# The order of two TensorE steps in an attention: queries of a later tile and the transposes of y

**Profiler page.** One profiled execution on the slowest core, in us unless ns is written; L12 is line 12 of the kernel. 1 busy time (PEld: TensorE's weight loads), 2 busy tenths in 40 slices (PEclk: granted clock), 3 DMA queues, 4 the chain that ended last, 5 costly groups with the idle time before them and its releaser, 6 DMA issues. The chain is left out here.

```text
span 1437.8 us, 21248 instructions
## 1 busy us (share of the span) xinstructions
PE 1075.8 (75%) x5980; PEld 842.5 (59%) x5981; DVE 970.3 (67%) x1769; ACT 647.4 (45%) x1054; POOL 739.0 (51%) x712
## 2 busy tenths in 40 slices
PE   0164673999978378898999999976556839999775
PEld 0022563999957265565565656533235729999664
DVE  5736542555568616999999999999655524555575
ACT  0211311555522138878777777764112215555321
POOL 2330774000067428898798898895416750000585
PEclk9996786999987689999999999999687779999877
DMA  7462322444433100000000000000231224444344
GB/s 267 148 210 95 136 91 88 122 141 139 121 95 101 57 2 4 3 2 4 2 4 4 2 4 2 2 2 2 66 154 70 94 80 124 144 134 130 103 139 139
DMA packets 90006, 116.05 MB, mean 81 GB/s; under 512 B 16464, under 2 KB 80720, under 8 KB 89040
## 3 DMA queue, kind: packets, MB, share of 16 engines
q1 hardware_dynamic: 65360, 68.90, 15.1%
q0 software_dynamic: 12288, 33.57, 7.3%
q10 hardware_dynamic: 12288, 12.74, 2.7%
HBM read 57.30 MB, written 56.89 MB: 79 GB/s over the span
## 5 line engine op out<-in xcount | busy, mean ns | idle before, releaser
L1552 POOL TENSOR_TENSOR at_feat<-at_feat,at_p 128x1024 f32<-128x1024 f32 x132 | 250.7, 1904 | 54.5 <-DVE at_p L1493 39.4
L1146 PE MATMUL at_psS<-at_feat,at_tri 128*128 128x512 f32 x528 | 249.3, 598 | 15.6 <-DVE at_prod L1398 15.0
L1398 DVE TENSOR_TENSOR at_prod<-at_psS,at_qs 128x1024 f32<-128x1024 f32 x132 | 159.7, 1210 | 7.9 <-PE at_psS L1146 7.8
L1414 DVE TENSOR_REDUCE at_y<-at_prod 128x64 f32<-128x1024 f32 x132 | 159.3, 1207 | 0.1
L1146 PEld LDWEIGHTS at_psS<-at_feat,at_tri 128*128 128x128 f32 x528 | 94.3, 190 | 95.4 <-issue 92.9
L1562 POOL TENSOR_TENSOR at_turns<-at_kvs,theta_turns 128x1024 f32<-128x1024 f32 x66 | 130.3, 1975 | 9.5 <-ACT at_kvs L1302 9.5
L1271 ACT ACTIVATE at_psA<-at_turns 128x512 f32<-128x512 f32 x132 | 79.1, 599 | 76.8 <-DVE at_turns L1406 75.7
L1168 PE MATMUL at_psW<-wchi,at_xh 128*128 128x288 f32 x264 | 83.4, 316 | 34.5 <-ACT at_qs L1264 31.9
L1406 DVE SCALAR_TENSOR_TENSOR at_turns<-at_psA,at_turns 128x512 f32<-128x512 f32 x132 | 89.7, 679 | 12.3 <-ACT at_psA L1271 12.3
L1168 PEld LDWEIGHTS at_psW<-wchi,at_xh 128*128 128x128 f32 x264 | 51.3, 194 | 58.8 <-issue 57.0
L804 POOL MEMSET f2c_idle<- 1x2 f32 x1 | 0.1, 89 | 164.3 <-POOLq L892 164.3
(11 more groups left out here) (416 smaller groups left out, 3329.6 us busy)
## 6 DMA issues: line engine op xcount, KB each, us to landing
slots_x<-f1r_zeros ACTq DMA_DIRECT2D x13, 768.0 KB, 10.7
f1e_xs<-slots_x SPq DMA_DIRECT2D x39, 256.0 KB, 2.8
slots_y<-f1e_out SPq DMA_DIRECT2D x39, 256.0 KB, 2.2
f2e_xs<-slots_x SPq DMA_DIRECT2D x39, 256.0 KB, 2.7
slots_y<-f2e_out SPq DMA_DIRECT2D x39, 256.0 KB, 2.2
x_all<-in_x SPq DMA_DIRECT2D x8, 512.0 KB, 13.1
out_x<-x_all SPq DMA_DIRECT2D x8, 512.0 KB, 3.2
f1r_w2raw<-in_w2t SPq DMA_DIRECT2D x10, 256.0 KB, 6.5
```

What stands on the lines that cost most here:

```text
L1146: ins = pe.matmul(psS[j % 2][:, i * GN:(i + 1) * GN], tri1[:, :], feat[n % 2][:, j * PCOLS + i * GN:j * PCOLS + (i + 1) * GN], start=True, ...
L1398: v.tensor_tensor(shape(prod[j][:, :]), shape(psS[j % 2][:, :]), q.unsqueeze(2).to_broadcast([P, 2, REP, HM]), ALU.mult).then_inc(prod_don ...
L1414: v.tensor_reduce(y[n % 2][:, j * HM:(j + 1) * HM], prod[j][:, :].rearrange("p (c g m) -> p g c m", c=2, m=M), AX.XY, ALU.add).then_inc(su ...
L1552: g.tensor_tensor(f, f, w, ALU.mult).then_inc(v_ready, 1)
```

**Timings so far.**

| what | value |
|---|---|
| device time, median of 3 (range) | 1444.1 us (1438.6 to 1445.67) |
| profiled execution, its own time | 1439.53 us |
| its span in the trace | 1437.8 us |
| busy over the span: TensorE matmul | 1075.8 us (75%) |
| VectorE | 970.3 us (67%) |
| GpSimd | 739.0 us (51%) |
| ScalarE | 647.4 us (45%) |

**Computes.**

```
z = x @ W_in                              # 256 memory, 32 score, 512 query columns
z_mem = causal depthwise conv, 4 taps (z[..., :288]);  q = z[..., 288:]
p_w = exp(clip(score_scale * s_raw, -20, 20) + log_tw)   # one weight per token and head, 32 heads
phi = k_val[..., None] * theta            # 32 x 8 x 8 phases per token
den    = cumsum(p_w, axis=1)
num_re = cumsum(p_w * cos(phi), axis=1);  num_im = cumsum(p_w * sin(phi), axis=1)
s_re, s_im = num_re / den, num_im / den
out_re = sum(s_re * qr + s_im * qi, -1);  out_im = sum(s_im * qr - s_re * qi, -1)
y = silu(out_re * norm * W_re + out_im * norm * W_im)
x = x + y @ W_out
```

**Modification.** In TensorE's loop the query projection of tile n+4 is issued ahead of the transposes of y of tile n-1; it was issued behind them. No instruction is added or removed, and the other engines' programs stay as they are. The two steps write different PSUM banks (at_psW and at_psV). Iterations 1 to 28 hold both of them.

```
                     transposes(n)
                     weights_sum(n)
                     sums(n, 3)
+                    project_queries(n + 4)
                     turn_out(n, n - 1)
-                    project_queries(n + 4)
```

**Predicted.** The prediction took TensorE's wait for the query copy, once per tile, to bound the kernel, with the delay reaching VectorE. Growth of 28 x 0.9 = 25 us, less about 1 us of slack, led to 1468 us, range 1448 to 1482 us.

**Outcome.** Slower: a run takes 1.7% more time than it did.

| | before | after |
|---|---|---|
| device time, median (range), 6 runs each | 1439.26 us (1438.52 to 1445.67) | 1465.17 us (1464.1 to 1468.44) |
| ratio after to before, 95% interval | | 1.0172 (1.0149 to 1.0195) |
| span of the profiled execution | 1437.8 us | 1464.1 us |

The account below looks back on a forecast made before the run.

Parts of the forecast that it names:

- this wait binds: Attention, ahead of the memory projection: TensorE's one large wait, 0.9 us per tile, lasts until ScalarE has copied the queries.
- the queries no longer cover the chain behind the transposes: Attention, per tile: some 1.5 us of query matmuls move ahead of the transposes, so the query copy comes 1.0 us later.
- TensorE has no slack although VectorE is nearly always busy: Attention: VectorE is busy 137 of 140 us, yet TensorE hardly has slack, so the delay reaches VectorE through the sums.
- The growth of the wait: Iterations 1 to 28: TensorE's wait for the query copy grows to about 1.8 us per tile, 28 x 0.9 = 25 us.
- 1 us coming back from slack: Between TensorE and VectorE: one-time slack gives back about 1 us of the loss.
- The rival: Attention: slack per tile is larger, ScalarE catches up, few idle VectorE microseconds are won, 1441 us; within 0.5% given 0.15.

**Why the prediction was right in its result, and which terms missed.**

The main cause of the 1.7% is one wait. The memory projection and the query projection write one PSUM bank, at_psW; the next memory projection cannot start until ScalarE has copied the queries out, and ScalarE reaches that copy only behind the high part of the transposed y, a sine and a cosine. Transposing y later pushes the copy later. TensorE's wait for it grew from 31.9 to 52.1 us over the kernel, by 20.2 us, and the span by 26.3, from 1437.8 to 1464.1 us.

- **That this wait binds, and that the queries no longer cover the chain behind the transposes,** was right, and is shown from both sides. In one tile TensorE resumed 3.28 us behind the start of the high copy, as before (3.27), but the sums alone stood between, and it waited 1.60 us in place of 0.71. With the order of before and only the query copy one activation (0.60 us) later, the wait was 51.5 us and the kernel 1.0163 of before, as slow as with the change (1.0172). With the changed order and the copy moved ahead of sine and cosine, the wait was 3.4 us and the kernel 0.9975 of before; the order of before with the same copy gave 0.9966. Without the wait the order of the two steps makes no difference that these intervals can tell.
- **That TensorE has no slack although VectorE is nearly always busy** was right. VectorE, busy 137.20 of 140 us before, was busy 129.54 in the same stretch after, and its wait for the sums rose from 7.8 to 30.2 us. In one tile VectorE waited 1.04 us for the sums where it had waited 0.31, so the delay reached it.
- **The growth of the wait, 28 times 0.9 us = 25 us, was too large a term,** in both factors. It measured 20.2 us, in 25 waits of 0.81 us more each. Of the 28 iterations that hold both steps only 25 are followed by one that still projects the memory of a tile (the last of the 33 tiles is projected in iteration 26), and only there can TensorE wait for the copy. The prediction had each wait ending near 1.8 us. Twenty ended at 1.60 to 1.70 us and five, where ScalarE also normalises a tile of x, at 2.09 or 2.24. Before, one wait of four was already 1.41 to 1.47 us, because ScalarE was late through VectorE, and could grow by only 0.2.
- **A term was missing: TensorE's granted clock.** In the iterations with the change it fell to half its rate, 1.2 from 2.4 GHz, for some microseconds in four tiles that had no such fall before (one fall near the end of the attention is in both kernels, and one more there in the changed one cost nothing: the last 91.4 us of the attention are as long as before). A tile with such a fall took 16.21 to 16.30 us where its like without one took 14.63, 1.6 us more; by that four of them make an estimate of 6.5 us. Over the 25 tiles that end in the waits that grew, TensorE was busy 5.2 us longer for the same matmuls.
- **The sum came close partly by luck.** Over these 25 tiles the changed kernel took 23.4 us more: 20.2 of copy waits, 5.2 of slower matmuls, less 2.1 where TensorE waited less for GpSimd (the prediction had 1 us coming back from slack). Another 3.3 us of the 26.3 arose ahead of the first changed iteration: 1.7 ahead of the attention and 1.5 in a tile where the clock fell behind a wait of 1.94 us, while before, the same wait in the same tile was followed by the full clock. No run shows whether the change has a part in these. The prediction's 25 - 1 = 24 us was added to 1444.1 us, the median of three executions; the median of six is 1439.26. So the forecast rise was 24 us against 25.9 measured, and 1468 us lay near 1465.17, with one term too large, one missing and a base 5 us too high.
- **The rival, that ScalarE catches up and only VectorE's few idle microseconds are won,** did not come true for the full move, but it has a core. With half of the query matmuls moved, the kernel took 1.0029 of before and the wait grew by 5.0 us only: ScalarE was busy with an earlier activation when the transposes were done, and in one tile the high copy started 0.97 us behind the transposes' start before, 0.41 with half of the matmuls moved and 0.42 with all: about the first 0.5 us of the move is hidden.

The falls of the clock look like this in the timeline of the changed kernel, memory projection, 675 us (start, length):

```profile
675.34 0.37 PE L1168 MATMUL at_psW<-wchi,at_xh 128*128 128x288 f32 x1 [2.24 <-ACT at_qs L1264]
675.55 0.29 PE L1168 MATMUL at_psW<-wchi,at_xl 128*128 128x288 f32 x1
...
675.94 0.38 PE L1168 MATMUL at_psW<-wchi,at_xl 128*128 128x288 f32 x1
676.11 0.44 PE L1168 MATMUL at_psW<-wclo,at_xh 128*128 128x288 f32 x1
676.35 0.44 PE L1168 MATMUL at_psW<-wchi,at_xh 128*128 128x288 f32 x1
...
677.79 2.69 PE L1146 MATMUL at_psS<-at_feat,at_tri 128*128 128x512 f32 x4
```

TensorE waits 2.24 us, resumes at full rate, and 0.6 us later the same matmul takes 0.44 in place of 0.29 us and starts come 0.24 in place of 0.13 us apart. The Trainium skill, "TensorE: Matmul & The Clock Gate", section "HAM oscillation — how this bites in real kernels", says of a kernel whose short batches of matmuls alternate with longer waits, for DMA, that each wait throttles the engine again and the next batch starts slow. The trace agrees in part: of the 25 waits of the changed iterations four of the five longest (2.09 to 2.24 us) were followed by a slow tile and none of the 20 of 1.60 to 1.70 us was. But the slow matmuls began some 0.3 to 1.1 us behind the restart and not at it, and one of the five waits had none.

The Trainium skill, "Perfetto Trace Analysis", section "Optimizing Tensor Performance", advises independent groups of matmuls to rotate through different PSUM banks so that emptying one overlaps the next group. The trace agrees on what it costs not to: all of the 52.1 us are TensorE waiting for the one bank of both projections to be emptied. A second bank for them was not tried; emptying the one sooner was, and took that wait to 3.4 us.

**What to carry to other kernels.**

Where two groups of matmuls share a PSUM bank, follow the chain that empties it backwards through the other engine's program: here it begins at a small transpose on the same TensorE, and what stands between that transpose and the reuse of the bank is cover. A swap that adds no work still loses about the cover that it takes away, less what the other engine's own lateness hides, so price both from one tile of the timeline. To cut such a wait, move the emptying copy ahead of work that nobody waits for as soon: that was worth 0.3% in the order of before and all of the 1.7% in the changed one. Where exactly it goes matters too: with the changed order it gave 0.9975 of before right behind the high copy and 1.0031 right ahead of it, and why was not settled. And count the waits that can grow, not the iterations that change: here 25, not 28.

**What the runs showed of the hardware.**

The added waits cost more than their length. Over the 25 tiles that end in the waits that grew, TensorE's idle time grew by 18.2 us in the changed kernel and its busy time, for the same matmuls, by 5.2. With the transposes first and the copy one activation later these are 15.9 and 3.5 us.

The length of a wait alone does not decide whether the clock falls. Of the five waits of 2.09 to 2.24 us in the changed kernel one, at 797.26 us, was followed by a full-rate tile of 14.63 us. With the copy one activation later six waits of TensorE measured 2.23 to 2.30 us, and three of them were followed by a fall (659.55, 779.07 and 898.61 us) and three not (600.55, 720.11 and 839.61). A wait of 1.94 us ended at 554.63 in the kernel before and at 556.37 in the changed one, ahead of the same instructions; only in the changed one was it followed by a fall.

The clock also fell where TensorE hardly waited for the copy. This is the steady part of the kernel with the changed order and the copy behind the high part (columns as above, the granted clock third from last):

```profile
578.00:962.00 384.00, 354.42 (x1477) 226.52 (x1476) 373.97 (x513) 286.14 (x429) 333.76 (x225) 0.96 0.02 3
```

TensorE waits there for other things, about as long at a time: 2.19 us for GpSimd, for example, and the four matmuls of sums behind that wait take 3.05 in place of 1.88 us:

```profile
601.09 0.76 PE L1239 MATMUL at_psE<-at_p,at_tri 128*128 128x128 f32 x2 [2.19 <-POOL at_before L1602]
...
602.07 3.05 PE L1146 MATMUL at_psS<-at_feat,at_tri 128*128 128x512 f32 x4
```

The mean clock is 0.96 here and the kernel is still 0.9975 of before, whose steady part has 1.00. That TensorE had the slack for it once the copy wait was gone is the likely reading, and was not tested. What makes the clock fall in one tile and not in its like was not settled.
